# z kept as token block by channel in a fused convolution, gate and expert kernel

### What does this kernel compute?

```python
# x = x + layernorm(attn(layernorm(x)));  x = x + layernorm(ffn(layernorm(x)))
z = einsum('bth,eh->bet', x, w_in) + b_in[None, :, None]     # 512 channels: two branches of 256
za, zb = (z[:, :h, :], z[:, h:, :])
ca = causal_depthwise_conv(za, w_a, b_a)                     # 64 taps per channel
cb = causal_depthwise_conv(zb, w_b, b_b)
cat = concatenate([ca * sigmoid(cb), cb * sigmoid(ca)], axis=1)
return einsum('bet,he->bth', cat, w_out) + b_out
```

### What does the change do?

z is laid out as branch, window, channel instead of channel, window. A projection eviction then writes two runs of 256 channels instead of 512 single elements 256 bytes apart. The convolution's moving operand takes one element every 1024 bytes where it took a run of 64, and its evictions write one element every 1024 bytes along the windows. take_slab goes: turn_gate reads a unit's results from the tile itself, and TensorE's part of the gate pipeline is unrolled instead of looped. shift_down becomes two instructions per chunk. The weights and taps held in the tile move to the part of batch 6 (RAW_BATCH), whose evictions now do the waiting that batch 0 did. The load of the first experts' weights waits for the last turn instead of the last slab.

```diff
-    zw = zw_t[:, :].rearrange("p (c w) -> p c w", w=W)
+    zw = zw_t[:, :].rearrange("p (a w c) -> p a w c", a=2, w=W)
...
+    def half_chunk(q, g):
+        return zw[:, 0, :, q * PAIRS + g * (PAIRS // 2):q * PAIRS + (g + 1) * (PAIRS // 2)].rearrange("p w c -> p c w")
+    def z_window(b, i):
+        return zw[:, :, b * NB + 2 * i + 1, :]
...
 # TensorE, convolve
-                                       zw[:, a * D + q * PAIRS + cc, :], start=True, stop=True)
+                                       zw[:, a, :, q * PAIRS + cc], start=True, stop=True)
...
 # TensorE, turn_gate
-            pe.wait_ge(slab_ready, u + 1)
-                    op = pe.transpose(ps[:, 2 * s + k, j * P:(j + 1) * P], slab[s][:, j, k * P:(k + 1) * P], ident[:, :])
+                    op = pe.transpose(ps[:, 2 * s + k, j * P:(j + 1) * P], zw_t[:, bass.ds(u * (SB * D) + j * D + k * P, P)], ident[:, :])
...
-        _pipeline(pe, gate_step)
+        for n in range(NS + LAST_STAGE):
+            gate_step(n, n % 2)
...
 # ScalarE
-            act.activation(zw[:, :, b * NB + 2 * i + 1:b * NB + 2 * i + 2].rearrange("p c o -> p (c o)"), ps[:, 4 + i, :],
+            act.activation(z_window(b, i), ps[:, 4 + i, :].rearrange("p (a c) -> p a c", a=2),
...
-            if b == 0:
+            if b == RAW_BATCH:
                 act.wait_ge(hankel_written, 48)
...
-            act.activation(zw_t[:, bass.ds(q * (PAIRS * W) + PAIRS // 2 * W, PAIRS // 2 * W)], ps[:, 2 * s + 1, :],
-                           ACT.Copy).then_inc(conv_out_a, 1)
+            act.activation(half_chunk(q, 1), ps[:, 2 * s + 1, :].rearrange("p (c w) -> p c w", w=W), ACT.Copy).then_inc(conv_out_a, 1)
...
 # VectorE
-            dve.tensor_copy(zw_t[:, bass.ds(q * (PAIRS * W), PAIRS // 2 * W)], ps[:, 2 * s, :]).then_inc(conv_out_v, 1)
+            dve.tensor_copy(half_chunk(q, 0), ps[:, 2 * s, :].rearrange("p (c w) -> p c w", w=W)).then_inc(conv_out_v, 1)
...
-        def take_slab(u, s):
-
-            if later(u, 2):
-                dve.wait_ge(gT_ready, DB * (u - 1))
-            src = zw[:, 0:D, bass.ds(u * SB, SB)].rearrange("p c j -> p j c")
-            dve.tensor_copy(slab[s], src).then_inc(slab_ready, 1)
```

More of the change, by code:

```diff
@@ L41 @@
 SHIFT_AHEAD = 2
+RAW_BATCH = B - 2
 NK = B * CAP // P
@@ L169, in sandwich_kernel @@
     pick = late(2 * T + 6 * CAP)
-    slab = [late(SB * D).rearrange("p (j c) -> p j c", c=D) for _ in range(2)]
     gated = [late(CB * STOK).rearrange("p (c t) -> p c t", t=STOK) for _ in range(2)]
@@ L185, in sandwich_kernel @@
     ew2 = pick[:, 2 * T + 4 * CAP:2 * T + 6 * CAP].rearrange("p (a c) -> p a c", a=2)
[L187 to L190, removed]
+    raw = (RAW_BATCH * NB) * D
+    raw_win = zw_t[:, raw:raw + CB * D].rearrange("p (e d) -> p e d", d=D)
+    raw_wout = zw_t[:, raw + 1024:raw + 1024 + DB * C2].rearrange("p (k e) -> p k e", e=C2)
+    raw_wab = zw_t[:, raw + 2048:raw + 2048 + CB * TAPS].rearrange("p (k t) -> p k t", t=TAPS)
+    tapsT = zw_t[0:TAPS, raw + 2560:raw + 2560 + C2].rearrange("p (q a c) -> p q a c", a=2, c=PAIRS)
     xT_hi = [sb(f"xT_hi{s}", [P, DB, T], F32R, first) for s in range(2)]
@@ L244, in sandwich_kernel @@
     conv_ready = sem("conv_ready"); conv_out_v = sem("conv_out_v"); conv_out_a = sem("conv_out_a")
-    slab_ready = sem("slab_ready"); gT_ready = sem("gT_ready"); sig_ready = sem("sig_ready")
+    gT_ready = sem("gT_ready"); sig_ready = sem("sig_ready")
     gate_ready = sem("gate_ready")
@@ L287, in early_windows, with later_windows @@
     def early_windows(q, lo, hi, first):
[L289 to L294, removed]
+        return zw[lo:hi, :, first::2, q * PAIRS:(q + 1) * PAIRS]
+    def later_windows(q, a, lo, hi, first):
+        part = zw[lo:hi, a, :, q * PAIRS:(q + 1) * PAIRS].rearrange("p (b w) c -> p b w c", w=NB)
+        return part[:, :, first:first + NB - 3:2, :]
+    def half_chunk(q, g):
+        return zw[:, 0, :, q * PAIRS + g * (PAIRS // 2):q * PAIRS + (g + 1) * (PAIRS // 2)].rearrange("p w c -> p c w")
+    def z_window(b, i):
+        return zw[:, :, b * NB + 2 * i + 1, :]
     block = ctx.enter_context(nc.Block())
@@ L388, in load_weights @@
             sp.dma_start(raw3[s], w3_v[e]).then_inc(w_loaded[s], 16)
-        sp.wait_ge(slab_ready, NS)
+        sp.wait_ge(gT_ready, DB * NS)
         load_weights(0, 0)
@@ L442, in pad_before @@
         def pad_before(b):
-            pool.tensor_scalar(zw[0:BLK, :, b * NB:b * NB + 1].rearrange("p c o -> p (c o)"), bin_sb[0:BLK, :], -1.0, 1.0,
+            if b == RAW_BATCH:
+                pool.wait_ge(win_T, 1)
+                pool.wait_ge(wout_T, 1)
+                pool.wait_ge(tapsum_ready, 1)
+                pool.wait_ge(hankel_written, 48)
+            pool.tensor_scalar(zw[0:BLK, :, b * NB, :], bin_sb[0:BLK, :].rearrange("p (a c) -> p a c", a=2), -1.0, 1.0,
                                ALU.mult, ALU.mult).then_inc(pad_ready, 1)
@@ L813, in out_z @@
             act.wait_ge(x_rstd, b + 1)
-            act.activation(zw[:, :, b * NB + 2 * i + 1:b * NB + 2 * i + 2].rearrange("p c o -> p (c o)"), ps[:, 4 + i, :],
+            act.activation(z_window(b, i), ps[:, 4 + i, :].rearrange("p (a c) -> p a c", a=2),
                            ACT.Copy, scale=rstd[0][s][:, i:i + 1]).then_inc(z_out_a, 1)
         def shift_down(q):
-            act.activation(later_windows(q, 0, BLK, 2), later_windows(q, BLK, P, 1), ACT.Copy).then_inc(shifted_a, 1)
+            for a in range(2):
+                op = act.activation(later_windows(q, a, 0, BLK, 2), later_windows(q, a, BLK, P, 1), ACT.Copy)
+            op.then_inc(shifted_a, 1)
         for k in range(DB):
@@ L1065, in out_z @@
             dve.wait_ge(x_rstd, b + 1)
-            dve.tensor_scalar(zw[:, :, b * NB + 2 * i + 1:b * NB + 2 * i + 2].rearrange("p c o -> p (c o)"), ps[:, 4 + i, :],
+            dve.tensor_scalar(z_window(b, i), ps[:, 4 + i, :].rearrange("p (a c) -> p a c", a=2),
                               rstd[0][s][:, i:i + 1], None, ALU.mult).then_inc(z_out_v, 1)
@@ L1189, in gate_step @@
                 keep_logits(n - 7, 1 - s)
-            if _on(n, -1):
-                take_slab(n + 1, 1 - s)
             if _on(n, 2):
@@ L1196, in _ @@
         dve.wait_ge(beff_ready, 1)
-        take_slab(0, 0)
         dve.wait_ge(rowbase_ready, 1)
```

### What did one profiled run look like?

The page is one execution under the profiler, slowest core; times in us unless marked ns, Lnnn a source line. Parts: engine busy times, 40 slices in busy tenths (PEclk is TensorE's granted clock), DMA queues, the critical chain, the costliest instruction groups (busy, mean ns, idle before and its releaser), DMA issues.

```text
span 600.2 us, 10887 instructions
## 1 busy us (share of the span) xinstructions
PE 508.5 (85%) x3550; PEld 447.3 (75%) x3550; DVE 364.1 (61%) x787; ACT 311.9 (52%) x520; POOL 292.2 (49%) x285
## 2 busy tenths in 40 slices
PE   5999799978999997506999999999999999999200
PEld 4788699977778886404888888898888889989200
DVE  3887334359999885482655665555566554554284
ACT  3455544435656675512655556555546655543164
POOL 1234000004566555526246667666666766623677
PEclk9999899999999999556999999999999999999755
DMA  8561477620433346303536576555567755513775
GB/s 254 131 176 27 115 220 226 190 72 32 145 105 105 110 152 212 121 0 105 196 79 165 160 175 166 132 116 136 160 163 175 166 123 119 142 21 37 157 251 210
DMA packets 64639, 83.26 MB, mean 139 GB/s; under 512 B 9825, under 2 KB 51681, under 8 KB 63585
## 3 DMA queue, kind: packets, MB, share of 16 engines
q1 hardware_dynamic: 51648, 65.30, 34.8%
q0 software_dynamic: 12288, 16.79, 15.9%
q10 hardware_dynamic: 672, 0.79, 0.4%
HBM read 60.44 MB, written 21.36 MB: 136 GB/s over the span
## 4 chain that ended last, share of the span: by engine, by line
PE 67%; DVE 16%; issue 5%; POOL 4%; ACT 4%; DMA 3%; DVEq 0%; POOLq 0%; ACTq 0%
PE ps L567 50%; PE ps L637 9%; PE ps L739 2%; DVE bn L1030 2%; DVE zw L1143 2%; DVE zw L1136 2%; ACT zw L872 2%; POOL nmr L434 1%; PE ps L684 1%; PE ps L665 1%; DVE fin_bn L1320 1%; DMA ffn_sum<-yrow,rowT 1%; DVE mv L1037 1%; DVE idx L1217 1%; DVE zw L1212 1%
## 5 line engine op out<-in xcount | busy, mean ns | idle before, releaser
L1284 DVE TENSOR_TENSOR hid<-ps,silu 128x512 f32<-128x512 f32 x64 | 44.3, 692 | 115.0 <-PE ps L567 101.9
L431 POOL TENSOR_TENSOR rstd<-vare,mhalf 128x2 f32<-128x2 f32 (+1 forms) x40 | 30.6, 764 | 153.0 <-DVE vare L1045 153.0
L567 PE MATMUL ps<-rT_hi,w_hi 128*128 128x512 f32 x256 | 100.8, 394 | 1.4 <-DVE rT_lo L1274 1.4
L513 POOL DMA_INDIRECT ffn_sum<-yrow,sidx x48 | 77.5, 1615 | 47.4 <-ACT yrow L974 40.0
L567 PE MATMUL ps<-rT_lo,w_hi 128*128 128x512 f32 x256 | 100.5, 393 | 0.0
L567 PE MATMUL ps<-rT_hi,w_lo 128*128 128x512 f32 x256 | 100.4, 392 | 0.0
L567 PE MATMUL ps<-w_hi,hid_hi 128*128 128x256 f32 x256 | 73.6, 287 | 0.0
L567 PE MATMUL ps<-w_lo,hid_hi 128*128 128x256 f32 x256 | 72.4, 283 | 0.0
L567 PE MATMUL ps<-w_hi,hid_lo 128*128 128x256 f32 x256 | 72.4, 283 | 0.0
L960 ACT ACTIVATE silu<-ps 128x512 f32<-128x512 f32 x64 | 38.3, 598 | 54.9 <-PE ps L567 54.9
L505 POOL DMA_INDIRECT stage<-ffn_tokens,gidx x48 | 53.3, 1111 | 21.6 <-issue 11.0
(11 more groups left out here) (135 smaller groups left out, 1029.3 us busy)
## 6 DMA issues: line engine op xcount, KB each, us to landing
stage<-in_L_ffn_w SPq DMA_DIRECT2D x48, 512.0 KB, 5.0
x_region<-hankel_rows SPq DMA_DIRECT2D x16, 512.0 KB, 4.4
x_region<-in_L_attn_x SPq DMA_DIRECT2D x8, 512.0 KB, 5.2
x_region<-hankel_rows SPq DMA_DIRECT2D x32, 128.0 KB, 4.5
zw<-in_L_attn_x SPq DMA_DIRECT2D x16, 256.0 KB, 2.9
ffn_sum<-zeros SPq DMA_DIRECT2D x16, 256.0 KB, 2.4
ffn_tokens<-zw SPq DMA_DIRECT2D x16, 256.0 KB, 2.1
stage<-ffn_sum SPq DMA_DIRECT2D x8, 512.0 KB, 5.0
```

What stands on the lines that cost most here:

```text
L431: pool.tensor_tensor(rstd[k][s][:, 0:n], vare[k][s][:, 0:n], mhalf[:, 0:n], ALU.pow).then_inc(rstd_done, 1)
L513: pool.indirect_dma_start(out=acc_dram, out_offset=bass.IndirectOffsetOnAxis(ap=numbers[:, k:k + 1], axis=0), in_=yrow[s][:, k, :], in_off ...
L567: op = pe.matmul(o, a, m, start=n == 0, stop=n == len(todo) - 1)
L1284: dve.tensor_tensor(hid[f % 2][:, :], ps[:, 3 + 2 * (f % 2), :], silu[f % 2][:, :], ALU.mult).then_inc(hid_ready, 1)
```

### How fast was the old version?

| what | us |
|---|---|
| median of 3 runs (lowest, highest) | 604.41 (601.99, 604.48) |
| the profiled execution | 602.16 |
| its span | 600.2 |
| busy: TensorE matmul, VectorE, ScalarE, GpSimd | 508.5, 364.1, 311.9, 292.2 |

### Faster or slower?

Run time went up by 2.2%.

The changed kernel takes 615.97 us (median of 4 runs, 615.47 to 619.46) against 604.44 us (4 runs) for the kernel before: a ratio of 1.0219, 95% interval 1.0194 to 1.0244. It is slower by about 2%. The profiled execution took 615.47 us with a span of 613.2 us, 13.0 us more than before.

What follows compares the result with a forecast made beforehand. TensorE was taken to bound convolution and projection, and VectorE the gate stage until its slab copies went, then TensorE. The sum 604.4 - 10 - 1.3 - 1.8 + 0.6 gave about 592 us, 8 in 10 between 583 and 630.

Steps and rivals of the forecast that it cites:

- The step that failed: Convolution: the moving read, one column every 1024 bytes, was taken to keep 55 ns per 64 columns like the strided load.
- The rival: Convolution: moving read falls to VectorE's strided-copy pace, 83 ns per record, adding 28 us, ending at 620; slower given 0.40.
- 0.6 us less per unit: Gate stage: slab copies of 1.34 us leave VectorE, TensorE becomes the bound, so each unit gains only 0.6 us.
- the tightest engine: Gate stage before the change: VectorE, busy 24.13 us of a steady 26.8 us in four units.
- the 10 forecast: Gate stage: 10 us gained in all, from 0.6 us per unit.
- the projection's start and last eviction: Projection: evictions fall from 1185 towards 692 ns; only the start and last eviction gain, about 1.8 us.
- The first slab copy: Before the gate stage's transposes: removing the first slab's copy, which precedes every transpose, gains 1.3 us.
- the slower last eviction of the convolution: End of the convolution: evictions turn strided and only the last one shows, 0.6 us lost.
- The convolution's evictions: Convolution: strided evictions grow to about 1.2 us; with the 0.69 us shift, under 2 of 3.5 us per chunk.

### Why the forecast of 592 us was wrong

**The main cause.** The kernel became slower because its convolution, which TensorE bounds, grew from 56.6 to 84.3 us, and it grew because the moving operand, the slice of z that streams through TensorE, now steps by 1024 bytes from one element to the next. With each row padded by four unused elements, so that the step is 1040 bytes, the convolution took 62.5 us and the kernel 596.2 us: 21.8 of the 27.7 us hang on the round step. The evictions are not the cause: with the moving operand read in runs of 32 bytes and the evictions left at their step of 1024, the convolution took 58.2 us. The other 5.9 us fit a price of reading in steps at all; in the kernel before, a step of 32 bytes alone brought 56.6 to 63.9 us.

**The step that failed.** The forecast argued that the stationary load is strided already (128 bytes) and keeps 55 ns per 64 columns, took the moving read to keep that pace too, and so put nothing into its sum for it. That moved evidence from one operand to another, and from one step to another. The records took 82.3 ns, and the term put at nothing measured 27.7 us. The row of the kernel before showed a strided load beside a contiguous moving read, and nothing of a strided moving read or of two strided streams together. With the stationary operand laid in a run and the moving one left at 1024 bytes, 84.3 us fell to 74.9, so the load's step cost 9.4 us here; both streams in steps took 82.3 ns, more than either alone (55 for the load, 73 for the moving read). That it cost next to nothing before is the author's estimate, from the pace alone: 55 ns per 64 columns is 0.86 ns per column, and the output projection of the gate stage, both of whose operands lie in runs, ran at 0.84 (1.73 us for eight records of 256 columns). No run laid the load in a run beside a contiguous moving read.

**The rival had the right number and the wrong reason.** The forecast's strongest way to the other side was that the moving read might fall to the pace of VectorE's strided copy, 83 ns per record, and the kernel end at 620 us; 82.3 ns and 615.97 us were measured. But a pace set by strided reading as such would hold at every step. In a sweep, a run that gave each chunk of 64 records of the convolution another step, a chunk took 3.46 to 3.52 us at a step of one element, 3.74 to 3.95 us at steps of 3, 4, 5, 8, 252 and 255 elements, 3.67 us at 16, and 4.78 to 4.95 us at 64, 128 and 256. The agreement of 83 and 82.3 was chance.

The small cost by itself rises from 3.46 to 3.52 us at step 1 through 3.63 at 2 and 3.74 at 3 to 3.92 us at 4, rises no further at 5 and 8 (3.89 and 3.90 us), and is lower again at 16 (3.67 us). What sets it is not shown. The sweep's first expectation, one full price from some step between 3 and 8 on, did not come either: the 4.78 to 4.95 us at 256, 512 and 1024 bytes against 3.84 us at 1008 do not fit one price.

**The gate stage: the right mechanism, a size that its row did not give.** The forecast was 0.6 us less per unit, because TensorE would become the bound once the slab copies of 1.34 us left VectorE. A unit went from 6.83 to 6.10 us, and TensorE was busy 24.41 of 24.41 us in four of them. But 1.9 us of idle TensorE time in four units, from which the 0.6 was argued, are 0.48 us per unit; the rest of the 0.73 us is TensorE's own busy time, which fell from 25.40 to 24.41 us in four units. The forecast called VectorE the tightest engine before, but in the 26.8 us that it went by TensorE was the busier (24.90 us against 24.13). What is true is that VectorE held TensorE up: all 1.9 us of idle time were waits for its copy of the router's logits. The loop of TensorE, which was also written out, had no part in the gain: written out alone in the kernel before, it left the time the same (ratio 1.0002, 0.998 to 1.0024).

From the first turn to the start of routing the stage lost 12.1 us against the 10 forecast, and that agreement is in part luck. At the end of the stage TensorE's work thins out, and its granted clock falls from 1.00 to 0.50, at a different point in each run; in the kernel before TensorE was busy for 6.00 of 6 us (224 to 230 us), then for 3.62 of 6, both at 1.00, and then the clock fell, to 0.77 from 236 to 238 us and 0.50 from there. In five kernels with the changed gate stage, which differ from each other only in the convolution ahead of it or by the padding, this way took 108.5, 108.6, 109.4, 111.3 and 112.1 us (the changed kernel itself 108.6, the padded one 112.1), and the granted clock of its last 12 us was 0.94, 0.93, 0.79, 0.50 and 0.50. The kernel before took 120.8 us with 0.50 there. At the same clock the gain is thus 8.6 to 9.5 us, and some 3 us of the 12.1 go with the clock: four matmuls of the router took 2.05 us at 0.50 and 1.11 at 1.00. The last 12 us of the kernel before, the changed kernel and the padded one:

```profile
core 0: us, PE busy (x) PEld busy (x) DVE busy (x) ACT busy (x) POOL busy (x), PEclk, DMA share, GB/s
237.74:249.74 12.00, 9.64 (x34) 7.45 (x34) 2.49 (x13) 6.57 (x11) 3.02 (x3) 0.50 0.66 219
```

```profile
250.20:262.20 12.00, 7.84 (x42) 6.07 (x43) 2.90 (x15) 7.56 (x14) 4.84 (x6) 0.93 0.92 304
```

```profile
232.39:244.39 12.00, 9.64 (x34) 7.45 (x33) 2.14 (x12) 6.58 (x11) 3.03 (x3) 0.50 0.65 207
```

Why the clock falls, and why earlier in one run than in another, is open.

**Start and evictions were right in size.** The forecast had the projection's start and last eviction give 1.8 us; the convolution began 2.1 us earlier, with evictions of 750 ns instead of 1185 on VectorE and 690 instead of 1243 on ScalarE. The first slab copy, which stood before the first turn, was to give 1.3 us and the slower last eviction of the convolution to take 0.6; the way from the last convolution record to the first turn got 0.9 us shorter. The convolution's evictions were expected at 1.2 us and hidden; they took 1.01 us and were hidden.

**What stays open.** The sweep gives 4.78 to 4.95 us per chunk at 1024 bytes, the changed kernel 84.3 / 16 = 5.27. In the sweep all records read the same 64 elements and the shifts had run ahead; which of the two saves the rest was not tried. Nor is it shown why the round steps are dear, or which others are: only steps were varied, none between 64 bytes (3.67 us) and 256 bytes (4.94 us), and no multiple of 256 bytes that is not a power of two.

### What carries over to other kernels?

A layout that spares a copy on one engine may hand a strided read to another; price it on the engine that bounds that stage, and do not take the load's pace (55 ns per record here) as proof for the operand that streams (82.3 ns). When TensorE has to read with a large step, pad the row so that the step is not 256, 512 or 1024 bytes, the three that were dear here (4.78 to 4.95 us per chunk against 3.84 at 1008 bytes): 4 elements in 256 turned a loss of 2.2% into a gain of 1.1%. Count not the whole of a copy taken off one engine as gain: here 1.34 us per unit were removed from VectorE and 0.73 us gained, and then TensorE was busy for 24.41 of 24.41 us in four units.

### What did the hardware show unexpectedly?

- TensorE's moving read in fp32: 64 records of 64 columns took 3.46 and 3.52 us contiguous, 3.84 us at a step of 1008 bytes, 4.78 to 4.95 us at 1024, all at a granted clock of 1.00.
- Evictions do not follow the same order: VectorE's write with one element every 1024 bytes took 1012 ns, every 1040 bytes 1128 ns.
- The 128-byte step of the stationary load costs 9.4 us over 1024 records when the moving read steps by 1024 bytes; beside a contiguous moving read the records keep 55 ns with it.
